# A chunk's first batch of maxima half a step forward, and the transposed maxima at the front of the next step

## The chip, the cores and the metric

The kernel runs on one core of a Trainium2 chip. Its time is the device time of one execution in microseconds (us). The core's engines run their own instruction streams and meet by semaphores: TensorE (PE, matmuls), VectorE (DVE), ScalarE (ACT), GpSimd (POOL) and SyncE (SP, which issues DMAs).

## The reference

A Perceiver-like net with 128 queries of width 256 and a context of 12,544 rows runs four layers, each with a cross attention over the context, a self attention and a feed-forward part. The change touches the cross attention of three of them (in code order L0, L1 and L3), which compute the same core:

```python
q = split_heads(x_q @ Wq + bq) * dp_scale      # 16 heads of 16, 128 queries
k = split_heads(x_kv @ Wk + bk)                # 12,544 keys
v = split_heads(x_kv @ Wv + bv)
attn = jnp.einsum('bhic,bhjc->bhij', q, k)
...
attn = jax.nn.softmax(attn, axis=-1)
o = jnp.einsum('bhij,bhjc->bhic', attn, v)
...
return o @ Wo + bo
```

L0 has a causal mask that touches only the last keys; L1 has a mask over the keys, filled with -1e8; L3 mixes scores of rotated and plain queries, which the kernel does by turning its queries once. L0's feed-forward part uses weights quantized to 4 bits in blocks of 32.

## The kernel before

The three cross attentions are one class. "First layer" is here L0 (about 20 to 430 us of the span), "masked layer" L1 (543 to 975 us), "third layer" L3 (1249 to 1660 us). The keys are taken in 49 chunks of 256, one per step; a softmax over so many keys is done with a running shift per query and head, which is updated once per block of four chunks.

A steady step s does on TensorE, in an order written out by hand in `tensor`:

- the K projection of chunk s (`pe_project`, L829), whose result ScalarE drains (in the masked layer VectorE, L1330) and GpSimd splits into a high and a low half (`split_keys`, L1222 and L1224);
- the exact scores of chunk s - 6 in eight "units" u0 to u7 (`pe_unit`, L910). Each goes to one of two PSUM banks and is drained by ScalarE's exponential (L1050);
- two batches of approximate scores of chunk s - 1 for the maxima (`pe_batch`, L861; in the masked layer with fill matmuls L856 ahead), d=0 for the first half of the heads and d=1 for the second. They use one set of four PSUM banks, so a batch waits until VectorE has reduced the one before (`reduce_batch`, L1288, two reduces a batch). In the first five steps the wait is by halves of a batch;
- the attends of chunk s - 7, probabilities times values (`pe_attend`, L946);
- the V projection of chunk s (L833).

In steps 5, 9, 13, ... a block of four chunks is "turned": VectorE's `update_shift` (L1297 to L1309) makes the new shift from the maxima and stages it at the end of the step before; TensorE transposes the stage (`pe_turned`, L921) into one of the two exponent banks; ScalarE drains it (`act_turned`, L1085); SP loads it into the queries (`load_shift`), and from it TensorE makes a factor (`pe_factor`, L930), by which VectorE rescales the sums a step later (L1318). The transpose stands between the attends and u3. In steps 0 to 4 no exact scores exist yet; step 5 has the first transpose between its K projection and its batches; step 6 begins the exact scores. From step 17 on VectorE in the first layer also runs two operations a step that dequantize feed-forward weights (L1251 to L1265), between its two reduces of the step. GpSimd splits contexts too (`split_context`, L1204 and L1207). Steps 49 to 55 have only exact scores, attends and what is left of the maxima.

The order of work on VectorE in a steady step is: keys (masked layer), reduce d=0, rescale if due, dequantize, reduce d=1, update_shift if due.

## Time and profile before

| | us |
|---|---|
| median of three runs | 1737.86 (1735.96 to 1740.72) |
| the profiled execution | 1728.72 |
| its span | 1726.9 |
| busy: TensorE, VectorE, ScalarE, GpSimd | 1569.3, 1021.3, 954.8, 697.5 |
| ordinary step, first and third layer | 7.93 |
| ordinary step, masked layer | 8.40 |

The times in the rows come from the profiled execution, which is 9.1 us below the median. In a timeline a row joins instructions of one line that follow each other; its length is from the first one's start to the last one's end, and matmul ends overlap the next start, since they are pipelined. The step lengths are read from start to start. In brackets stands how long the engine was idle before the row and what ended that.

### The profile page before, as it was taken

How to read it: one execution, taken by the hardware profiler on the slowest of the kernel's cores; microseconds unless marked ns; L12 is line 12 of the kernel's file. 1: busy time of each engine (PE TensorE's matmuls, PEld its weight loads, DVE VectorE, ACT ScalarE, POOL GpSimd, SP SyncE). 2: the span in 40 equal slices, each digit the busy share in tenths (PEclk: the TensorE clock that was granted, in tenths of full speed). 3: DMA queues.
4: the chain of work that ended last, by engine and by line, in shares of the span. 5: the costliest groups of instructions: out<-in, count | busy, mean ns of one | idle time of the engine just before them, and what ended most of it. 6: DMA issues, size and time to landing. Idle time of an engine off the chain costs nothing. (4 is left out here: it accounts for less than half of the span.)

```text
span 1726.9 us, 48550 instructions
## 1 busy us (share of the span) xinstructions
PE 1569.3 (91%) x19973; PEld 1362.8 (79%) x19973; DVE 1021.3 (59%) x1427; ACT 954.8 (55%) x1834; POOL 697.5 (40%) x625
## 2 busy tenths in 40 slices
PE   6999999999777999999999897987499999999965
PEld 5888888888556888888888686876388888888852
DVE  7667787774446877667766252013576666666622
ACT  4677777777313466666666522211167777777742
POOL 5655555551004655555553000000275555555202
PEclk9999999999977999999999998978699999999986
DMA  7665555554045676555554345590365555555430
GB/s 179 176 185 131 127 133 125 127 125 102 1 157 121 182 202 152 143 139 138 142 141 117 96 168 189 202 326 15 95 171 148 135 133 128 131 130 133 102 104 4
DMA packets 149245, 235.42 MB, mean 136 GB/s; under 512 B 24200, under 2 KB 64516, under 8 KB 148100
## 3 DMA queue, kind: packets, MB, share of 16 engines
q1 hardware_dynamic: 141090, 225.09, 49.8%
q10 hardware_dynamic: 7938, 7.23, 1.6%
q8 instruction: 161, 2.64, 0.6%
q14 instruction: 56, 0.46, 0.1%
HBM read 107.06 MB, written 0.23 MB: 62 GB/s over the span
## 5 line engine op out<-in xcount | busy, mean ns | idle before, releaser
L1288 DVE TENSOR_REDUCE L_xattn_maxima<-L_xattn_ps 128x4 f32<-128x1024 f32 x588 | 691.2, 1218 | 337.9 <-PE L_xattn_ps L861 334.1
L1050 ACT ACTIVATE L_xattn_p_ring<-L_xattn_ps 128x512 f32<-128x512 f32 x1176 | 677.6, 598 | 301.5 <-PE L_xattn_ps L910 286.1
L910 PE MATMUL L_xattn_ps<-L_xattn_q_packed,L_xattn_k_packed 128*128 128x256 f32 x2352 | 457.8, 298 | 8.6 <-ACT L_xattn_p_ring L1050 4.7
L910 PEld LDWEIGHTS L_xattn_ps<-L_xattn_q_packed,L_xattn_k_packed 128*128 128x128 f32 x2352 | 337.9, 190 | 65.0 <-issue 29.6
L946 PE MATMUL L_xattn_ps<-L_xattn_p_ring,L_xattn_v_ring 128*17 128x128 f32 x9408 | 289.3, 273 | 1.0 <-ACT L_xattn_p_ring L1050 1.0
L1222 POOL TENSOR_TENSOR L_xattn_k_ring<-L_xattn_k_full,consts 128x512 fp32r<-128x512 f32 x147 | 154.7, 1053 | 279.2 <-ACT L_xattn_k_full L1063 157.8
L829 PE MATMUL L_xattn_ps<-L_xattn_ctx_halves,L_xattn_w_halves 128*128 128x256 f32 x1764 | 261.5, 286 | 0.5 <-POOL L_xattn_ctx_halves L1207 0.4
L946 PEld LDWEIGHTS L_xattn_ps<-L_xattn_p_ring,L_xattn_v_ring 128*17 128x17 f32 x9408 | 242.4, 97 | 23.6 <-ACT L_xattn_p_ring L1050 1.6
L833 PE MATMUL L_xattn_ps<-L_xattn_w_halves,L_xattn_ctx_halves 128*128 128x256 f32 x1764 | 259.9, 285 | 0.0
L829 PEld LDWEIGHTS L_xattn_ps<-L_xattn_ctx_halves,L_xattn_w_halves 128*128 128x128 f32 x1764 | 233.7, 194 | 3.7 <-issue 1.8
L833 PEld LDWEIGHTS L_xattn_ps<-L_xattn_w_halves,L_xattn_ctx_halves 128*128 128x128 f32 x1764 | 232.6, 192 | 2.2 <-issue 0.4
L1204 POOL TENSOR_TENSOR L_xattn_ctx_halves<-L_xattn_ctx_chunk,consts 128x512 fp32r<-128x512 f32 x129 | 134.4, 1042 | 212.6 <-PE L_xattn_ps L833 123.5
L1207 POOL TENSOR_TENSOR L_xattn_ctx_halves<-L_xattn_ctx_chunk,L_xattn_ctx_halves 128x512 fp32r<-128x512 f32 x147 | 190.1, 1293 | 17.9 <-ACT L_xattn_ctx_halves L1128 7.7
L1224 POOL TENSOR_TENSOR L_xattn_k_ring<-L_xattn_k_full,L_xattn_k_ring 128x512 fp32r<-128x512 f32 x147 | 191.0, 1300 | 11.5
L861 PE MATMUL L_xattn_ps<-L_xattn_k_ring,L_xattn_q_hi 32*128 32x256 f32 x2352 | 148.9, 312 | 11.5 <-DVE L_xattn_maxima L1288 7.8
L861 PEld LDWEIGHTS L_xattn_ps<-L_xattn_k_ring,L_xattn_q_hi 32*128 32x128 f32 x2352 | 108.7, 186 | 44.5 <-issue 15.6
L1075 ACT ACTIVATE L_xattn_v_ring<-L_xattn_ps 128x512 f32<-128x512 f32 x147 | 88.0, 599 | 57.2 <-PE L_xattn_ps L833 37.0
L1063 ACT ACTIVATE L_xattn_k_full<-L_xattn_ps,weights 128x256 f32<-128x256 f32 x196 | 81.7, 472 | 12.8 <-PE L_xattn_ps L829 12.8
L233 POOL TENSOR_SCALAR L_attn_rstd<-L_attn_mean_var 128x1 f32<-128x1 f32 x4 | 0.9, 223 | 190.6 <-DVE L_attn_mean_var L222 190.6
L856 PE MATMUL L_xattn_ps<-L_xattn_fill_rows,L_xattn_fill_terms 2*128 2x512 f32 x392 | 52.2, 501 | 3.9 <-DVE L_xattn_maxima L1288 2.1
L1318 DVE TENSOR_TENSOR L_xattn_ps<-L_xattn_ps,L_xattn_factor 128x512 f32<-128x512 f32 x36 | 24.9, 691 | 50.7 <-PE L_xattn_ps L946 50.7
L1330 DVE SCALAR_TENSOR_TENSOR L_xattn_k_full<-L_xattn_ps,weights,L_xattn_mask_chunk 128x256 f32<-128x256 f32 x98 | 42.6, 475 | 1.4 <-PE L_xattn_ps L829 1.0
(365 smaller groups left out, 1109.2 us busy)
## 6 DMA issues: line engine op xcount, KB each, us to landing
L_xattn_k_packed<-L_xattn_k_ring SPq DMA_DIRECT2D x588, 128.0 KB, 2.4
L_xattn_ctx_chunk<-in_ctx_chunks SPq DMA_DIRECT2D x147, 256.0 KB, 3.2
L_xattn_k_packed<-L_xattn_k_ring SPq DMA_DIRECT2D x588, 64.0 KB, 2.1
L_ffn_W<-in_experts_W SPq DMA_DIRECT2D x16, 1024.0 KB, 12.8
L_xattn_mask_chunk<-L_xattn_mask ACTq DMA_DIRECT2D x49, 128.0 KB, 3.1
L_xattn_ctxT<-in_ctxT SPq DMA_DIRECT2D x7, 896.0 KB, 8.5
L_xattn_ctx<-in_ctx SPq DMA_DIRECT2D x7, 896.0 KB, 7.0
weights<-in_pack_L_attn SPq DMA_DIRECT2D x10, 512.0 KB, 4.3
```

The source lines that it names most:

```text
L829: last = pe.matmul(L.ps[:, KV_BANK, d * KEYS:(d + 1) * KEYS], wk[:, b, e, d * P:(d + 1) * P], x[:, a, e, :], start=start, stop=stop, skip_ ...
L833: last = pe.matmul(L.ps[:, self.v_bank(n), t * D:(t + 1) * D], x[:, a, e, t * P:(t + 1) * P], wv[:, b, e, :], start=start, stop=stop, skip ...
L861: last = pe.matmul(bank[:, r, k * KEYS:(k + 1) * KEYS], self.q_hi[own, 8 * d + 2 * r + k, :], self.k_ring[own, slot, 0, d, :], start=not s ...
L910: last = pe.matmul(L.ps[:, bank, d * 2 * S:(d + 1) * 2 * S], self.k_packed[s][:, quarter, d, half * P:(half + 1) * P], q[:, 2 * pair:2 * p ...
L946: last = pe.matmul(L.ps[q:q + DH + 1, ACC_BANK, col:col + S], self.v_ring[:, m % V_RING, half, h, :], self.p[t % P_RING][:, at, :], start= ...
L1050: act.activation(self.p[t % P_RING][:, 4 * quarter:4 * quarter + 4, :], L.ps[:, E_BANK[unit], :].rearrange("p (h n) -> p h n", n=S), ACT.Exp)\
L1075: act.activation(self.v_ring[:, n % V_RING, :, :, 0:DH].rearrange("p t h n -> p (t h) n"), L.ps[:, self.v_bank(n), :].rearrange("p (m n) - ...
L1204: pool.tensor_tensor(hi, self.ctx_chunk[c][:, :, :], wide(ones[:, 0:DC], KEYS), ALU.mult)\
L1207: pool.tensor_tensor(lo, self.ctx_chunk[c][:, :, :], hi.bitcast(F32), ALU.subtract)\
L1222: pool.tensor_tensor(hi, k[:, :, :], wide(ones[:, 0:DC], KEYS), ALU.mult).then_inc(L["k_hi_ready"], 1)
L1224: pool.tensor_tensor(lo, k[:, :, :], hi.bitcast(F32), ALU.subtract).then_inc(L["k_lo_ready"], 1)
L1288: dve.tensor_reduce(out[:, 4 * v:4 * v + 4], L.ps[:, M_BANK + 2 * v:M_BANK + 2 * v + 2, :] .rearrange("p b (k n) -> p (b k) n", k=2), AX_X ...
```

## The change

Each batch of maxima is issued half a step earlier: the middle of step s now holds d=1 of chunk s - 1, and the end of step s holds d=0 of the step's own chunk, behind its V projection. The batches are named by chunk instead of step. The transpose of a turning step moves from behind the attends to between the K projection and u1, on ScalarE ahead of u1. On VectorE update_shift moves from the end of the step before to behind that step's middle reduce, ahead of the rescaling and the dequantizing. In step 5 the order becomes: batch d=0 of chunk 4, K, transpose, batch d=1, V, and batch d=0 of chunk 5. Step 49 has one batch left, and the last block is turned in step 50 in place of 51.

```diff
 def turn_step(b):
-    return min(BLOCK * b + LAG - 1, NCHUNK + 2)
+    return min(BLOCK * b + LAG - 1, NCHUNK + 1)

 def turned_before(step):
-    return 3 if step < NCHUNK else 5
+    return 3 if step < LAG else 1 if step <= NCHUNK else 5

-    def pe_batch(self, pe, step, d):
-        n = step - 1
+    def pe_batch(self, pe, n, d):
...
-        for strips in ((0, 1), (2, 3)) if step < LAG else ((0, 1, 2, 3),):
+        for strips in ((0, 1), (2, 3)) if n < LAG - 1 else ((0, 1, 2, 3),):
...
             if step < LAG - 1:
-                self.pe_batch(pe, step, 0)
+                self.pe_batch(pe, step - 1, 0)
                 self.pe_project(pe, step, 0)
                 self.pe_project(pe, step, 1)
-                self.pe_batch(pe, step, 1)
+                self.pe_batch(pe, step - 1, 1)
...
             elif step == LAG - 1:
+                self.pe_batch(pe, step - 1, 0)
                 self.pe_project(pe, step, 0)
                 self.pe_project(pe, step, 1)
...
                 self.pe_turned(pe, b)
-                self.pe_batch(pe, step, 0)
+                self.pe_batch(pe, step - 1, 1)
                 self.pe_project(pe, step, 2)
                 self.pe_project(pe, step, 3)
-                self.pe_batch(pe, step, 1)
+                self.pe_batch(pe, step, 0)
             elif step < NCHUNK:
                 self.pe_project(pe, step, 0, 0, 4)
                 self.pe_unit(pe, m, 0)
                 self.pe_project(pe, step, 0, 4, 6)
                 self.pe_project(pe, step, 1)
+                if b is not None:
+                    self.pe_turned(pe, b)
                 self.pe_unit(pe, m, 1)
                 self.pe_unit(pe, m, 2)
-                self.pe_batch(pe, step, 0)
+                self.pe_batch(pe, step - 1, 1)
                 self.pe_attend(pe, m - 1, 0)
                 self.pe_attend(pe, m - 1, 1)
-                if b is not None:
-                    self.pe_turned(pe, b)
                 self.pe_unit(pe, m, 3)
...
                 self.pe_unit(pe, m, 6)
-                self.pe_batch(pe, step, 1)
+                self.pe_batch(pe, step, 0)
                 self.pe_unit(pe, m, 7)
             else:
                 self.pe_unit(pe, m, 0)
+                if step == NCHUNK:
+                    self.pe_turned(pe, b)
...
                 self.pe_unit(pe, m, 3)
-                self.pe_batch(pe, step, 0)
+                self.pe_batch(pe, step - 1, 1)
                 self.pe_attend(pe, m - 1, 1)
                 self.pe_unit(pe, m, 4)
-                if b is not None:
+                if step > NCHUNK and b is not None:
                     self.pe_turned(pe, b)
...
                 self.pe_attend(pe, m, 0)
-                self.pe_batch(pe, step, 1)
...
-            self.act_unit(act, m, 1)
-            self.act_drain_k(act, step)
-            self.act_unit(act, m, 2)
-            for u in range(3, 9):
+            for u in range(1, 9):
                 if u == turned_before(step) and b is not None:
                     self.act_turned(act, b)
...
                 if u < 8:
                     self.act_unit(act, m, u)
+                if u == 1:
+                    self.act_drain_k(act, step)
...
         for step in range(STEPS):
             b = block_turned(step + 1)
-            if step < LAG - 1:
-                self.reduce_batch(dve, step, 0)
+            if step < LAG:
+                self.reduce_batch(dve, step - 1, 0)
             if step:
                 self.masked_keys(dve, step)
-            if step >= LAG - 1:
-                self.reduce_batch(dve, step, 0)
+            self.reduce_batch(dve, step - 1, 1)
+            if b is not None:
+                self.update_shift(dve, o, b)
             if step >= BLOCK + LAG and (step - LAG) % BLOCK == 0:
                 self.rescale(dve, (step - LAG) // BLOCK)
             if self.dequantizing and step >= DEQUANTIZED_FROM:
                 for i in range(2):
                     self.dequantize(dve, o, 2 * (step - DEQUANTIZED_FROM) + i)
-            self.reduce_batch(dve, step, 1)
-            if b is not None:
-                self.update_shift(dve, o, b)
+            if step >= LAG - 1:
+                self.reduce_batch(dve, step, 0)
```

## Rows read from the trace of the kernel before

**Rows 1.** Page, busy time, share of the span, instructions of each engine.

```profile
PE 1569.3 (91%) x19973; PEld 1362.8 (79%) x19973; DVE 1021.3 (59%) x1427; ACT 954.8 (55%) x1834; POOL 697.5 (40%) x625
```

**Rows 2.** Windows view, an ordinary step (us, busy per engine (count), PEclk, DMA).

```profile
1579.00:1587.00 8.00, 8.00 (x123) 7.25 (x122) 4.78 (x5) 5.85 (x12) 4.70 (x5) 1.00 0.59 142
```

**Rows 3.** TensorE timeline, an ordinary step (start, length, operation, count).

```profile
1586.72 0.64 PE L829 MATMUL L_xattn_ps<-L_xattn_ctx_halves,L_xattn_w_halves 128*128 128x256 f32 x4
...
1588.40 0.64 PE L910 MATMUL L_xattn_ps<-L_xattn_q_packed,L_xattn_k_packed 128*128 128x256 f32 x4
...
1588.98 0.51 PE L861 MATMUL L_xattn_ps<-L_xattn_k_ring,L_xattn_q_hi 32*128 32x256 f32 x8
...
1591.87 0.88 PE L833 MATMUL L_xattn_ps<-L_xattn_w_halves,L_xattn_ctx_halves 128*128 128x256 f32 x6
...
1594.65 0.64 PE L829 MATMUL L_xattn_ps<-L_xattn_ctx_halves,L_xattn_w_halves 128*128 128x256 f32 x4
```

**Rows 4.** TensorE timeline, the turning step behind it.

```profile
1599.22 0.30 PE L921 MATMUL L_xattn_ps<-consts,L_xattn_stage 128*64 128x128 f32 x1
...
1600.22 0.87 PE L833 MATMUL L_xattn_ps<-L_xattn_w_halves,L_xattn_ctx_halves 128*128 128x256 f32 x6
...
1603.78 0.64 PE L829 MATMUL L_xattn_ps<-L_xattn_ctx_halves,L_xattn_w_halves 128*128 128x256 f32 x4
```

**Rows 5.** ScalarE timeline of that step; who waited before L921, whole span.

```profile
1599.56 0.27 ACT L1085 ACTIVATE L_xattn_stage_T<-L_xattn_ps 64x128 fp32r<-64x128 f32 x1 [0.98 <-PE L_xattn_ps L921]
...
  DVE L_xattn_stage L1309: 2.3, 10
```

**Rows 6.** TensorE and VectorE timelines, third layer, steps 5 and 6.

```profile
1271.31 0.30 PE L921 MATMUL L_xattn_ps<-consts,L_xattn_stage 128*64 128x128 f32 x1 [0.39 <-DVE L_xattn_shift L1303]
...
1274.57 0.50 PE L861 MATMUL L_xattn_ps<-L_xattn_k_ring,L_xattn_q_hi 32*128 32x256 f32 x4 [0.47 <-DVE L_xattn_maxima L1288]
...
1275.00 0.74 PE L829 MATMUL L_xattn_ps<-L_xattn_ctx_halves,L_xattn_w_halves 128*128 128x256 f32 x4
...
1279.09 0.51 PE L910 MATMUL L_xattn_ps<-L_xattn_q_packed,L_xattn_k_packed 128*128 128x256 f32 x2 [0.65 <-ACT L_xattn_p_ring L1050]
...
1271.08 0.17 DVE L1303 TENSOR_TENSOR L_xattn_shift<-L_xattn_stage 128x16 f32<-128x16 f32 x1
...
1272.16 4.62 DVE L1288 TENSOR_REDUCE L_xattn_maxima<-L_xattn_ps 128x4 f32<-128x1024 f32 x4 [0.91 <-PE L_xattn_ps L861]
```

**Rows 7.** Masked layer: step 5; fill and keys of a later step; windows view.

```profile
570.54 0.30 PE L921 MATMUL L_xattn_ps<-consts,L_xattn_stage 128*64 128x128 f32 x1 [2.11 <-DVE L_xattn_shift L1303]
...
575.43 0.71 PE L829 MATMUL L_xattn_ps<-L_xattn_ctx_halves,L_xattn_w_halves 128*128 128x256 f32 x4
...
705.68 0.51 PE L856 MATMUL L_xattn_ps<-L_xattn_fill_rows,L_xattn_fill_terms 2*128 2x512 f32 x4
...
707.14 0.88 DVE L1330 SCALAR_TENSOR_TENSOR L_xattn_k_full<-L_xattn_ps,weights,L_xattn_mask_chunk 128x256 f32<-128x256 f32 x2
...
570.80:574.30 3.50, 3.50 (x24) 3.22 (x24) 3.12 (x5) 0.27 (x1) 2.74 (x3) 0.51 0.26 66
```

**Rows 8.** VectorE and GpSimd timelines, the ordinary step of rows 3.

```profile
1589.52 2.35 DVE L1288 TENSOR_REDUCE L_xattn_maxima<-L_xattn_ps 128x4 f32<-128x1024 f32 x2 [0.68 <-PE L_xattn_ps L861]
...
1591.36 1.29 POOL L1224 TENSOR_TENSOR L_xattn_k_ring<-L_xattn_k_full,L_xattn_k_ring 128x512 fp32r<-128x512 f32 x1
...
1593.85 1.04 POOL L1204 TENSOR_TENSOR L_xattn_ctx_halves<-L_xattn_ctx_chunk,consts 128x512 fp32r<-128x512 f32 x1 [1.20 <-PE L_xattn_ps L833]
...
1594.41 2.36 DVE L1288 TENSOR_REDUCE L_xattn_maxima<-L_xattn_ps 128x4 f32<-128x1024 f32 x2 [2.54 <-PE L_xattn_ps L861]
```

**Rows 9.** VectorE and GpSimd timelines, an update in another turning step.

```profile
1400.48 1.06 DVE L1309 TENSOR_TENSOR L_xattn_stage<-L_xattn_shift,L_xattn_stage 128x16 f32<-128x16 f32 x1
...
1400.47 1.04 POOL L1222 TENSOR_TENSOR L_xattn_k_ring<-L_xattn_k_full,consts 128x512 fp32r<-128x512 f32 x1 [1.89 <-ACT L_xattn_k_full L1063]
```

**Rows 10.** Lines view, first layer, VectorE, 180 to 400 us (busy, mean ns).

```profile
L1259 DVE TENSOR_TENSOR weights<-weights,L_xattn_block_scale 128x512 f32<-128x512 f32 x8 | 7.6, 946 | 0.1
```

More of the change, by code:

```diff
@@ L1277, in turn_queries, with reduce_batch @@
         o.after(dve.tensor_tensor(self.qT[:, :, :], self.qT[:, :, :], self.qT_swapped[:, :, :], ALU.add))
-    def reduce_batch(self, dve, step, d):
-        n = step - 1
+    def reduce_batch(self, dve, n, d):
         if not 0 <= n < NCHUNK:
```

## The prediction

> **What bounds the kernel now.** I read the page's busy times first: TensorE is busy 91% of the span, VectorE 59%, ScalarE 55% and GpSimd 40% [rows 1]. The page's chain gives no engine more than 1%, so the stages have to be read one by one. The windows view of an ordinary step in the third attention layer shows TensorE busy 8.00 of 8.00 us at granted clock 1.00, with VectorE at 4.78 and ScalarE at 5.85 [rows 2]. The order of TensorE's instructions is therefore the time of a steady step. It lasts 1594.65 − 1586.72 = 7.93 us [rows 3], and a step that only swaps two of its parts stays at 7.93.
>
> Every fourth step also turns a block of maxima. The one behind lasts 1603.78 − 1594.65 = 9.13 us [rows 4], 1.20 more. Part of that is the transpose (L921) and the exponent-bank wait behind it: from the transpose to the V projection 1.00 us [rows 4], where two units and a change to the next kind of matmul take 1588.98 − 1588.40 = 0.58 in an ordinary step [rows 3]. So the transpose costs about 0.42; the other 0.78 is the factor matmuls, which stay. Why it costs that: ScalarE drains the transpose 0.34 after it starts, for 0.27 [rows 5], and the second unit behind it needs that bank again. Ahead of the transpose PE waits for the staged maxima 2.3 us in 10 turning steps together [rows 5].
>
> The other place is the warm-up. In step 5 VectorE's maxima, not TensorE, end last: four reduces take 4.62 us without a break, and TensorE's last batch there waited 0.47 for one of them [rows 6].
>
> **The change part by part.** The total number of batches, transposes, reduces and updates is the same. Four things get a price.
>
> *Step 5, three batches in place of two.* Third layer: the update's last operation ends at 1271.08 + 0.17 = 1271.25 [rows 6]. Before, the first batch came behind the transpose and VectorE waited 0.91 for it [rows 6]; in the new order the batch of chunk 4 stands ahead of K, so VectorE runs on at once. The four reduces then end at 1271.25 + 4.62 = 1275.87. The new third batch, d=0 of chunk 5, needs all four banks free and so starts behind them; a batch's slot on PE is 1275.00 − 1274.57 = 0.43 [rows 6]. K of step 6 starts at 1276.4 where it started at 1275.00: +1.4. The first layer runs the same code here and is taken the same: +1.4. Masked layer: the transpose waited 2.11 for the update and started at 570.54 [rows 7], so the update ended near 570.5; + 4.62 of reduces, + 0.88 for the masked keys that now stand between them [rows 7] with about 0.2 for the fill rows, + 0.43, + about 0.3 for the four fill matmuls (0.51 by their row, most of it overlapped [rows 7]) = 576.9, against 575.43 [rows 7]: about +1.6 (1.1 without the fill's two parts). Sum **+4.4**. Bounds: 0.5 a layer (the new batch's slot alone, if the reduces find cover), 1.5; and 0.5 more in the masked layer, 4.9.
>
> *The transpose at the front.* In its new place it stands between K and units 1 and 2, which a batch follows. It starts where unit 1 did; unit 2 reuses its bank 0.66 later (0.34 + 0.27 and the semaphore, as now), and the batch follows 0.44 behind: 1.10 against 0.58 [rows 3], so 0.52 a turning step, 0.10 more than now. Ten steady turning steps in each of three layers: +2.8 to +3. Against it stands the wait for the staged maxima, 2.3 us at most [rows 5]: the update now runs behind the middle reduce of the step before and is done long ahead. I take −1.0, since part of that wait overlaps the drain of the attends. Together **+1.8** (+0.5 to +3). ScalarE's K drain moves behind the transpose's 0.27 and stays covered, because the keys' high halves are ready by 1591.36 (where the low half's row begins) [rows 8] and the batch that now needs them in the same step comes where the last batch stood, whose reduce began at 1594.41 [rows 8]. SP issues the shift's load earlier in the step, and the context load queued behind it with it; POOL's split of the next context waits for PE's V, not for that load [rows 8]: nothing.
>
> *The update ahead of the weights' operations.* Behind the middle reduce, which ends at 1589.52 + 2.35 = 1591.87, the update takes seven small operations (0.17 each [rows 6], about 1.5 with the gaps). There GpSimd is at work: L1224 from 1591.36 for 1.29 and L1204 from 1593.85 for 1.04 [rows 8]. Such a meeting has a row: the update's last subtraction took 1.06 instead of 0.17 while L1222, begun 0.01 earlier, ran 1.04 [rows 9]. In the second and third layers this is covered, 1591.87 + 1.5 + 0.9 = 1594.27 against the reduce at 1594.41 [rows 8]. In the first layer the dequantizing operations stand behind the update and ahead of that reduce. The reduce may end no later than the batch that needs its banks: 1588.98 + 7.93 = 1596.91 against 1594.41 + 2.36 = 1596.77, a slack of 0.14, and 0.66 with the transpose now ahead of that batch. Seven update steps meet a pair of operations of up to 0.95 each (L1259, mean 946 ns [rows 10]). At best nothing is late; at worst an overrun of some 0.7 each, 5 us. I take half, 0.36 × 7 = **+2.5**: the longest pair alone goes 0.2 past the room (1591.87 + 1.5 + 1.9 = 1595.27 against 1594.41 + 0.66 = 1595.07), and a meeting adds up to 0.9, while the short pairs leave room.
>
> The Trainium skill ("SBUF — State Buffer", section "Who interferes with whom") says the pair of ports that VectorE shares with GpSimd is an exclusive lock, held for a whole instruction, and that a VectorE operation with two SBUF inputs contends. The 1.06 agrees with it; the rule speaks against moving the update to where GpSimd is busy, and taken for every such meeting it gives the third rival below.
>
> *The tail.* Step 49 has one batch instead of two, 0.43 less a layer, and block 12 is turned in step 50 instead of 51, among units that wait for ScalarE anyway. Bounds −0.43 and +0.3 (the transpose's 0.42, partly in such waits, and less of the batch): **−0.2** a layer, −0.6.
>
> Sum: 4.4 + 1.8 + 2.5 − 0.6 = **+8.1 us**. The profiled execution took 1728.72 us (span 1726.9), 9.1 below the median 1737.86 of the runs shown; the sum is on the former, and I put it on the median unscaled: 1737.86 + 8.1 = **1746.0**. A measurement of this kernel can tell about 0.3%, 5.2 us, from no change.
>
> **The rivals.**
> 1. *The warm-up's cost is hidden.* Unit 4 of step 6 waited 0.65 for ScalarE's exponentials [rows 6]; if step 6 can absorb the later start, or the third batch finds its banks earlier, the 4.4 goes: 8.1 − 4.4 = +3.7, 1741.6, within 0.3%. Against it: ScalarE's run itself starts with step 6.
> 2. *The bank wait goes.* At the front the drain of the transpose might find ScalarE idle and units in other banks; then the transpose costs only its own slot, about 0.15 as half of its 0.30 [rows 4], 30 × (0.15 − 0.52) = −11.1: 8.1 − 11.1 = −3.0, 1734.9. This is the one that ends not slower, and it does so if unit 2 starts under 0.4 after the transpose. Against it: two banks serve all units, and the order of bank use around the transpose is the same as now. With the warm-up hidden too it would be 1730.5, faster by 0.4%.
> 3. *The port lock meets every update in the first layer*: +5 instead of +2.5, 1748.5.
> 4. *The clock falls in the warm-ups.* In the masked layer's step 5, behind the 2.11 wait, the granted clock was 0.51, that is 1.2 GHz, for 3.5 us [rows 7]; TensorE's wait ahead of the third batch, 1.4 us by the sum above, could bring this to the other layers. Half of 3.5 us lost at most in each: +1.75 × 3, 1751. The Trainium skill ("TensorE: Matmul & The Clock Gate", section "Why this matters for your kernels") says idle gaps between bursts send the clock back to half, which agrees with that row.
> 5. *Nothing measurable happens*, as the steady step is bound by the same matmuls: 1737.9.
>
> **How the numbers follow.** Forecast 0.50 (1743 to 1748.5), rival 1 0.20, rival 2 0.06, rival 3 0.10, rival 4 0.08, rival 5 0.06. The range, with the bounds of the terms: low 1.5 + 0.5 + 0 − 1.3 is +0.7, 1738.5; high 4.9 + 3 + 5 + 0.9 is +13.8, 1751.5. It leaves out rivals 2 and 5 and part of 4, about 0.16. Slower by over 0.3% (above 1743.1): 0.47 of the forecast, rivals 3 and 4, 0.65. Within: rival 1, most of 2, 5 and a rest, 0.32. Faster (under 1732.6): 0.03.
>
> **What would show it.** K of step 6 at 1.4 us later behind the same update; a VectorE row of four reduces without the 0.91 ahead; turning steps of 9.2 (third layer) with the 0.66 between the transpose and unit 2, and no waits of L921 for L1309; L861 waiting for L1288 in the first layer from 180 us on, absent in the third; ordinary steps at 7.93 still. The prediction is wrong if ordinary steps change their length, if the transpose's bank wait is gone, or if step 6 ends where it ended.

## The result, and the profile after

| | before | changed |
|---|---|---|
| median, 13 runs each | 1737.86 | 1744.65 (1739.18 to 1749.03) |
| ratio to before, 95% interval | | 1.0035 [1.002, 1.005] |
| a second comparison, 19 and 10 runs | 1739.52 | 1745.62, 1.0037 [1.0018, 1.0057] |
| the profiled execution, its span | 1728.72, 1726.9 | 1748.1, 1746.2 |

The change makes the kernel slower by 6.8 us by the medians; 8.1 were forecast. The two profiled executions differ by 19.4, which is not the size of the change: the first profile of the kernel before is the shortest execution of it on record, and that of the changed one is among its longer. So the sizes below are read from the lengths of steps, which repeat from profile to profile. The lines of the file have moved by one: L860 is the batch (L861 before), L909 the units (L910), L920 the transpose (L921), L1287 the reduces (L1288), L1086 ScalarE's drain of the transpose (L1085).

Windows view of the changed kernel, an ordinary stretch of the third layer (us, busy time per engine with its count, granted clock, DMA share, GB/s):

```profile
1606.20:1614.20 8.00, 8.00 (x122) 7.25 (x122) 6.32 (x12) 5.85 (x12) 4.73 (x5) 1.00 0.57 129
```

TensorE is busy 8.00 of 8.00 at full clock as in [rows 2], and ordinary steps keep 7.93. So the steady order of the batches is worth nothing, one way or the other; the change is in the turning steps, in the warm-up (steps 5 and 6) and in one stretch of the first layer.

TensorE timeline of the changed kernel, a turning step of the third layer (start, length, operation, count, and idle time with its releaser):

```profile
1614.27 0.64 PE L829 MATMUL L_xattn_ps<-L_xattn_ctx_halves,L_xattn_w_halves 128*128 128x256 f32 x4
...
1615.94 0.27 PE L920 MATMUL L_xattn_ps<-consts,L_xattn_stage 128*64 128x128 f32 x1
1615.99 0.47 PE L909 MATMUL L_xattn_ps<-L_xattn_q_packed,L_xattn_k_packed 128*128 128x256 f32 x2
1616.66 0.47 PE L909 MATMUL L_xattn_ps<-L_xattn_q_packed,L_xattn_k_packed 128*128 128x256 f32 x2 [0.20 <-ACT L_xattn_stage_T L1086]
1617.07 0.51 PE L860 MATMUL L_xattn_ps<-L_xattn_k_ring,L_xattn_q_hi 32*128 32x256 f32 x8
...
1623.51 0.64 PE L829 MATMUL L_xattn_ps<-L_xattn_ctx_halves,L_xattn_w_halves 128*128 128x256 f32 x4
```

From the transpose to the batch 1617.07 - 1615.94 = 1.13 us (1.10 forecast), and the second unit waits for ScalarE's drain of the same bank; it starts 0.72 behind the transpose. The step is 9.25 long, where [rows 4] had 9.13 and the steps of that kind in the kernel before lay at 9.13 to 9.21.

TensorE and VectorE timelines of the changed kernel, step 5 of the third layer:

```profile
1288.83 0.27 PE L920 MATMUL L_xattn_ps<-consts,L_xattn_stage 128*64 128x128 f32 x1
1289.97 0.50 PE L860 MATMUL L_xattn_ps<-L_xattn_k_ring,L_xattn_q_hi 32*128 32x256 f32 x4 [0.86 <-DVE L_xattn_maxima L1287]
1291.01 0.50 PE L860 MATMUL L_xattn_ps<-L_xattn_k_ring,L_xattn_q_hi 32*128 32x256 f32 x4 [0.54 <-DVE L_xattn_maxima L1287]
1291.44 1.70 PE L833 MATMUL L_xattn_ps<-L_xattn_w_halves,L_xattn_ctx_halves 128*128 128x256 f32 x12
1293.36 0.51 PE L860 MATMUL L_xattn_ps<-L_xattn_k_ring,L_xattn_q_hi 32*128 32x256 f32 x8 [0.22 <-DVE L_xattn_maxima L1287]
1293.92 0.71 PE L829 MATMUL L_xattn_ps<-L_xattn_ctx_halves,L_xattn_w_halves 128*128 128x256 f32 x4
...
1287.38 0.97 DVE L1301 SCALAR_TENSOR_TENSOR L_xattn_stage<-L_xattn_maxima,L_xattn_stage 128x16 fp32r<-128x16 f32 x1
1288.39 0.18 DVE L1302 TENSOR_TENSOR L_xattn_shift<-L_xattn_stage 128x16 f32<-128x16 f32 x1
1288.60 4.62 DVE L1287 TENSOR_REDUCE L_xattn_maxima<-L_xattn_ps 128x4 f32<-128x1024 f32 x4
```

The four reduces follow the update without the 0.91 of [rows 6]. From the update's end (1288.57) to K of step 6 it is 1293.92 - 1288.57 = 5.35 us, before 1275.00 - 1271.25 = 3.75: +1.60, and 1.4 was forecast. The same difference is +1.60 in the first layer of the second profile (5.36 against 3.76).

The same two events in the masked layer, VectorE and TensorE timelines: the kernel before (its K of step 6 is in [rows 7]), then the second profile of the changed kernel:

```profile
569.36 1.12 DVE L1303 TENSOR_TENSOR L_xattn_shift<-L_xattn_stage 128x16 f32<-128x16 f32 x1
```

```profile
573.86 1.15 DVE L1302 TENSOR_TENSOR L_xattn_shift<-L_xattn_stage 128x16 f32<-128x16 f32 x1
...
581.95 1.22 PE L829 MATMUL L_xattn_ps<-L_xattn_ctx_halves,L_xattn_w_halves 128*128 128x256 f32 x4
```

Before, 575.43 - 570.48 = 4.95; changed, 581.95 - 575.01 = 6.94: +2.0.

VectorE, GpSimd and TensorE timelines of the changed kernel, the first layer, where step 37 begins:

```profile
305.30 0.18 DVE L1308 TENSOR_TENSOR L_xattn_stage<-L_xattn_shift,L_xattn_stage 128x16 f32<-128x16 f32 x1
305.51 0.69 DVE L1259 TENSOR_TENSOR weights<-weights,L_xattn_block_scale 128x512 f32<-128x512 f32 x1
306.24 1.15 DVE L1261 TENSOR_SCALAR weights<-weights 128x512 f32<-128x512 f32 x1
307.42 2.36 DVE L1287 TENSOR_REDUCE L_xattn_maxima<-L_xattn_ps 128x4 f32<-128x1024 f32 x2
...
305.66 1.44 POOL L1204 TENSOR_TENSOR L_xattn_ctx_halves<-L_xattn_ctx_chunk,consts 128x512 fp32r<-128x512 f32 x1 [1.27 <-PE L_xattn_ps L833]
...
308.14 0.27 PE L920 MATMUL L_xattn_ps<-consts,L_xattn_stage 128*64 128x128 f32 x1
...
309.93 0.51 PE L860 MATMUL L_xattn_ps<-L_xattn_k_ring,L_xattn_q_hi 32*128 32x256 f32 x8 [0.59 <-DVE L_xattn_maxima L1287]
```

Update and weights' operations stand one behind the other up to 307.42, the reduce ends at 309.78, and the batch waits 0.59 for it. This step takes 9.91. Steps 21, 25, 33, 37, 41 and 45 of the first layer take 9.44, 9.54, 9.77, 9.91, 9.79 and 9.91 where the other turning steps take 9.25: 58.36 - 55.50 = 2.9 us. Not all of it is of the change, since in the kernel before the batch of step 25 waited for a reduce too. Its row there, in TensorE's timeline:

```profile
206.00 0.51 PE L861 MATMUL L_xattn_ps<-L_xattn_k_ring,L_xattn_q_hi 32*128 32x256 f32 x8 [0.37 <-DVE L_xattn_maxima L1288]
```

That step took 9.55 to 9.57 in three profiles of the kernel before and 10.56 in the other. Without it five steps are left, 48.82 - 46.25 = 2.6 us (2.5 forecast).

### The profile page after: what moved, and what is told of

It reads as the page before. It is cut to its first block and busy times, and to the rows that moved or that the text cites. A ratio compares the mean times of both kernels' runs of the same rounds, so it can differ in the third digit from the quotient of the medians.

```text
span 1746.2 us, 48535 instructions
## 1 busy us (share of the span) xinstructions
PE 1585.0 (91%) x19965; PEld 1378.9 (79%) x19973; DVE 1019.8 (58%) x1427; ACT 952.1 (55%) x1834; POOL 698.7 (40%) x625
## 5 line engine op out<-in xcount | busy, mean ns | idle before, releaser
L1287 DVE TENSOR_REDUCE L_xattn_maxima<-L_xattn_ps 128x4 f32<-128x1024 f32 x588 | 691.6, 1219 | 339.3 <-PE L_xattn_ps L860 336.4
L909 PE MATMUL L_xattn_ps<-L_xattn_q_packed,L_xattn_k_packed 128*128 128x256 f32 x2352 | 459.8, 299 | 11.9 <-ACT L_xattn_stage_T L1086 6.1
L909 PEld LDWEIGHTS L_xattn_ps<-L_xattn_q_packed,L_xattn_k_packed 128*128 128x128 f32 x2352 | 336.4, 190 | 74.5 <-issue 49.0
L1204 POOL TENSOR_TENSOR L_xattn_ctx_halves<-L_xattn_ctx_chunk,consts 128x512 fp32r<-128x512 f32 x129 | 135.2, 1048 | 191.1 <-PE L_xattn_ps L833 187.7
L860 PE MATMUL L_xattn_ps<-L_xattn_k_ring,L_xattn_q_hi 32*128 32x256 f32 x2352 | 150.5, 313 | 13.8 <-DVE L_xattn_maxima L1287 11.5
L860 PEld LDWEIGHTS L_xattn_ps<-L_xattn_k_ring,L_xattn_q_hi 32*128 32x128 f32 x2352 | 109.5, 186 | 47.6 <-issue 18.6
## 6 DMA issues: line engine op xcount, KB each, us to landing
L_ffn_W<-in_experts_W SPq DMA_DIRECT2D x16, 1024.0 KB, 12.8
```

The lines of the kernel that those rows point to most:

```text
L860: last = pe.matmul(bank[:, r, k * KEYS:(k + 1) * KEYS], self.q_hi[own, 8 * d + 2 * r + k, :], self.k_ring[own, slot, 0, d, :], start=not s ...
L909: last = pe.matmul(L.ps[:, bank, d * 2 * S:(d + 1) * 2 * S], self.k_packed[s][:, quarter, d, half * P:(half + 1) * P], q[:, 2 * pair:2 * p ...
L1204: pool.tensor_tensor(hi, self.ctx_chunk[c][:, :, :], wide(ones[:, 0:DC], KEYS), ALU.mult)\
L1287: dve.tensor_reduce(out[:, 4 * v:4 * v + 4], L.ps[:, M_BANK + 2 * v:M_BANK + 2 * v + 2, :] .rearrange("p b (k n) -> p (b k) n", k=2), AX_X ...
```

## The experiments

Each kernel is the changed one with the edit shown, unless it says otherwise. Verdicts rest on the lengths of steps in the profiles; times stand beside them.

**The transpose between the attends**

```diff
+    return 3 if step < NCHUNK else 1 if step == NCHUNK else 5     # turned_before
...
-                if b is not None:
-                    self.pe_turned(pe, b)
                 self.pe_unit(pe, m, 1)
                 self.pe_unit(pe, m, 2)
                 self.pe_batch(pe, step - 1, 1)
                 self.pe_attend(pe, m - 1, 0)
+                if b is not None:
+                    self.pe_turned(pe, b)
                 self.pe_attend(pe, m - 1, 1)
```

> The changed kernel with one part altered: in a steady turning step the transpose stands between the two halves of the attends (on ScalarE between units 2 and 3), where the units ahead of it are drained and about 1 us of attends stands behind it. Theory (the transpose's price is the wait for its exponent bank, 0.53 of the 1.13 us from it to the batch): the wait is covered, a turning step falls from 9.25 to about 8.85 (its slot of 0.1 to 0.2 and the factor's 0.78 stay), 30 turning steps give -12 us against the changed kernel: about 1733, some 0.3% under the kernel before. Rival (the price is TensorE's own, two changes of the kind of matmul): turning steps stay at 9.1 to 9.25, time 1741 to 1745.

TensorE timeline of this run, a turning step of the third layer:

```profile
1586.09 1.07 PE L945 MATMUL L_xattn_ps<-L_xattn_p_ring,L_xattn_v_ring 128*17 128x128 f32 x32
1587.09 0.30 PE L920 MATMUL L_xattn_ps<-consts,L_xattn_stage 128*64 128x128 f32 x1
1587.32 1.07 PE L945 MATMUL L_xattn_ps<-L_xattn_p_ring,L_xattn_v_ring 128*17 128x128 f32 x32
1588.31 0.74 PE L909 MATMUL L_xattn_ps<-L_xattn_q_packed,L_xattn_k_packed 128*128 128x256 f32 x4
```

Measured: turning steps 9.14 (third layer) and 9.62 (masked), 8.85 expected: a miss. No bank is waited for, yet from the first attend to unit 3 it takes 1588.31 - 1586.09 = 2.22 against 1.87 for the attends in one piece in an ordinary step: 0.35, of which 0.23 go by from the transpose to the next matmul. Another 0.07 stands ahead of the middle batch (see the next run). So between the attends the transpose has a price of its own, 0.35, without any wait for a bank. In the first layer the six long steps got longer by 0.36 each (9.81 to 10.27): in step 37 the batch starts 3.46 behind the step's begin in both runs, when the late reduce has ended, and the transpose now adds its 0.35 behind that wait, where it stood ahead of it. Time 1748.99, 1.0064 [1.0044, 1.0084].

**The transpose in its old place**

```diff
+    return 3 if step < NCHUNK else 1 if step == NCHUNK else 5     # turned_before
...
-                if b is not None:
-                    self.pe_turned(pe, b)
                 self.pe_unit(pe, m, 1)
...
                 self.pe_attend(pe, m - 1, 0)
                 self.pe_attend(pe, m - 1, 1)
+                if b is not None:
+                    self.pe_turned(pe, b)
                 self.pe_unit(pe, m, 3)
```

> The changed kernel with only the transpose put back behind the attends, as in the kernel before; batches and update stay moved. Theory: turning steps of the second and third layers return from 9.25 and 9.71 to 9.13 and 9.60, -0.11 each, 30 times: -3 us, about 1741.5; with the transpose no longer ahead of the batch that waits for the delayed reduce, the first layer's turning steps from step 33 on become longer (the room shrinks from 0.66 to 0.14), up to +0.5 each in four or five. Rival (the front place costs nothing, the 0.11 is from the moved batches): 9.25 stays.

TensorE timeline of this run, third layer: unit 1 and the middle batch of an ordinary step, then the last batch of that step and the same two rows of the turning step behind it; and VectorE's reduces of that last batch:

```profile
1545.44 0.64 PE L909 MATMUL L_xattn_ps<-L_xattn_q_packed,L_xattn_k_packed 128*128 128x256 f32 x4
1546.04 0.51 PE L860 MATMUL L_xattn_ps<-L_xattn_k_ring,L_xattn_q_hi 32*128 32x256 f32 x8
...
1550.91 0.51 PE L860 MATMUL L_xattn_ps<-L_xattn_k_ring,L_xattn_q_hi 32*128 32x256 f32 x8
...
1553.36 0.64 PE L909 MATMUL L_xattn_ps<-L_xattn_q_packed,L_xattn_k_packed 128*128 128x256 f32 x4
1554.03 0.51 PE L860 MATMUL L_xattn_ps<-L_xattn_k_ring,L_xattn_q_hi 32*128 32x256 f32 x8
...
1551.53 2.35 DVE L1287 TENSOR_REDUCE L_xattn_maxima<-L_xattn_ps 128x4 f32<-128x1024 f32 x2 [0.75 <-PE L_xattn_ps L860]
```

Measured: turning steps 9.21 to 9.22 (one 9.33) and 9.68 to 9.69, not 9.13 and 9.60. So putting the transpose back gains 0.03 to 0.04 and not 0.11. The other 0.07 stands ahead of the middle batch, which starts 0.67 behind unit 1 in the turning step (1554.03 - 1553.36) and 0.60 in the ordinary one. In the trace the reduce ahead of it starts 0.62 behind its batch (1551.53 - 1550.91), with the update ahead of it on VectorE, where ordinary steps have 0.54 (1589.52 - 1588.98 in [rows 3] and [rows 8]); it ends at 1553.88, and the batch starts 0.15 later. In the changed kernel the same 0.07 is covered by the transpose's bank wait. Why the reduce starts later behind the update is not shown. The first layer's six steps rise to 9.82 to 10.33, as expected of the smaller room. Time 1750.75, 1.0075 [1.0048, 1.0101]; 1741.5 was expected.

**The third batch in step 6**

```diff
                 self.pe_project(pe, step, 3)
-                self.pe_batch(pe, step, 0)                 # end of step 5
...
+                if step == LAG:                            # behind unit 1
+                    self.pe_batch(pe, step - 1, 0)
...
+                if step == LAG:                            # behind unit 5
+                    self.pe_batch(pe, step - 1, 1)
...
                 self.pe_unit(pe, m, 7)
+                if step == LAG:
+                    self.pe_batch(pe, step, 0)
```

VectorE's reduces follow in the same order.

> The changed kernel with only the warm-up altered: step 5 ends with its V projection, and step 6 takes three batches (chunk 5's two behind units 1 and 5, chunk 6's first behind unit 7). Theory (the warm-up's loss is the wait of step 6 behind VectorE's four reduces, 1.4 us in each layer, and the new idle time on TensorE that goes with it): from the transpose to step 6's first K 3.7 us or less instead of 5.09 in the third layer, step 6 at most 0.45 longer, no stretch at half clock around step 6 in the first and third layers; -3 us or more over three layers, about 1741. Rival (VectorE's chain of reduces is what counts, wherever the batches stand): step 6 or 7 gets longer by the 1.4 and the time stays at 1744.7.

TensorE and VectorE timelines of this run, third layer, steps 6 and 7:

```profile
1299.43 0.72 PE L829 MATMUL L_xattn_ps<-L_xattn_ctx_halves,L_xattn_w_halves 128*128 128x256 f32 x4 [0.78 <-ACT L_xattn_v_ring L1083]
...
1307.92 0.51 PE L860 MATMUL L_xattn_ps<-L_xattn_k_ring,L_xattn_q_hi 32*128 32x256 f32 x8 [1.15 <-DVE L_xattn_maxima L1294]
...
1302.06 2.36 DVE L1294 TENSOR_REDUCE L_xattn_maxima<-L_xattn_ps 128x4 f32<-128x1024 f32 x2 [4.58 <-PE L_xattn_ps L860]
```

A miss, and the rival's way or worse: 1756.24, 1.011 [1.0078, 1.0143]. K of step 6 came no earlier (5.35 behind the update in the first layer): without the third batch it waits 0.78 for ScalarE's drain of V in all three layers. VectorE then idled 4.58, and step 6 took 8.92 instead of 7.2 and step 7 8.27 instead of 7.93 (first and third layer); the last batch of step 6 waits 1.15 for the reduces. So the third batch was standing partly under a wait that is there anyway, and moving it into step 6 costs 2.1 us a layer more there.

**Dequantizing behind the reduce**

```diff
+            if step >= LAG - 1 and b is not None:
+                self.reduce_batch(dve, step, 0)
             if self.dequantizing and step >= DEQUANTIZED_FROM:
                 for i in range(2):
                     self.dequantize(dve, o, 2 * (step - DEQUANTIZED_FROM) + i)
-            if step >= LAG - 1:
+            if step >= LAG - 1 and b is None:
                 self.reduce_batch(dve, step, 0)
```

> The changed kernel with one order altered on VectorE in the first layer: in the steps with an update (one in four) the two dequantizing operations stand behind the reduce of d=0 instead of ahead of it. Theory (queueing: update and a long pair together don't fit ahead of the reduce): the first layer's turning steps of 9.46 to 9.91 return to 9.25, about -2.9 us in that layer, the time about 1742. Rival (the port lock: every update there is longer because GpSimd works beside it): they stay at 9.4 or more, since the update stands where it stood.

VectorE and TensorE timelines of this run, the same step of the first layer:

```profile
305.17 2.36 DVE L1287 TENSOR_REDUCE L_xattn_maxima<-L_xattn_ps 128x4 f32<-128x1024 f32 x2 [0.81 <-PE L_xattn_ps L860]
307.44 0.68 DVE L1259 TENSOR_TENSOR weights<-weights,L_xattn_block_scale 128x512 f32<-128x512 f32 x1
308.16 0.43 DVE L1261 TENSOR_SCALAR weights<-weights 128x512 f32<-128x512 f32 x1
...
308.14 0.51 PE L860 MATMUL L_xattn_ps<-L_xattn_k_ring,L_xattn_q_hi 32*128 32x256 f32 x8
```

As expected: the batch waits for nothing, the six steps take 9.25 (the last of them 9.40), and the layer from K of step 6 to its last exponential takes 388.5 where the second profile of the changed kernel has 391.1. The update stands where it stood, beside GpSimd, so the update alone makes nothing late. This run doesn't part the queue from the meeting with GpSimd, because the edit also takes the weights' operations away from GpSimd's L1204. The trace of the changed kernel does. In four of the five steps the last weights' operation ahead of the reduce began while L1204 ran (us; "alone" is the same operation with no GpSimd operation beside it, as in this run):

```
step  operation  alone  there  the step is longer by
33    L1259      0.69   1.46   0.52
37    L1261      0.43   1.15   0.66
41    L1263      0.43   1.30   0.54
45    L1265      0.69   1.41   0.66
```

Each was lengthened by 0.72 to 0.87, which is more than the step lost. So the queue alone would have fitted in these four steps, and the meeting makes them late; in step 21, where no weights' operation was lengthened (0.69 and 0.69), the queue alone costs 0.19. Time 1743.95, 1.0036 [1.0018, 1.0054]: by the median 0.7 less than the changed kernel's first, 1.7 less than its second, too little to tell the 2.6 to 2.7 us of the steps from nothing.

**The transpose inside the K projection**

```diff
                 self.pe_project(pe, step, 0, 4, 6)
-                self.pe_project(pe, step, 1)
                 if b is not None:
                     self.pe_turned(pe, b)
+                self.pe_project(pe, step, 1)
                 self.pe_unit(pe, m, 1)
```

> The changed kernel with one part altered: in a steady turning step the transpose stands ahead of the second half of the K projection (0.72 us of matmuls of the same kind), not behind it. With the transpose between the attends a turning step took 9.15 and the transpose cost 0.36 of PE's own time there, with no bank wait at all: 0.23 to the next matmul and 0.13 to change the kind of matmul. Theory (at the front the price is the bank wait, which the rest of K can cover, and there is no change of kind): the transpose then costs 0.12 to 0.23, turning steps fall from 9.25 to 8.85 to 8.95 in the third layer and from 9.71 to about 9.35 in the masked layer. Rival (the price of 0.4 to 0.5 is the transpose's own slot in any place): they stay at 9.1 or more.

TensorE timeline of this run, a turning step of the third layer:

```profile
1565.14 0.27 PE L920 MATMUL L_xattn_ps<-consts,L_xattn_stage 128*64 128x128 f32 x1
1565.17 0.96 PE L829 MATMUL L_xattn_ps<-L_xattn_ctx_halves,L_xattn_w_halves 128*128 128x256 f32 x6
1565.96 0.65 PE L909 MATMUL L_xattn_ps<-L_xattn_q_packed,L_xattn_k_packed 128*128 128x256 f32 x4
1566.55 0.51 PE L860 MATMUL L_xattn_ps<-L_xattn_k_ring,L_xattn_q_hi 32*128 32x256 f32 x8
```

Turning steps 8.79 to 8.81 (third layer, one 8.87) and 9.27 (masked, the last 9.56): 0.44 less than in the changed kernel, a little more than expected. From K's second half to the batch there is no wait left. 8.80 - 7.93 - 0.78 (the factor) leaves 0.09 for the transpose. So at the front the price was the bank wait. In the first layer five steps stay at 9.45 to 9.91 (21, 25, 33, 37 and 45), since their batch still waits for the late reduce. Time 1731.02, one execution.

**The gradual warm-up**

Step 5 runs as in the kernel before (K, transpose, first batch, V, second batch), step 6 has chunk 5's batches behind units 2 and 6, step 7 chunk 6's behind units 2 and 4, and step 8 three batches:

```diff
+                if step == LAG + 2:                        # behind K's first half
+                    self.pe_batch(pe, step - 1, 0)
...
                 self.pe_attend(pe, m - 1, 0)
+                if step == LAG + 2:
+                    self.pe_batch(pe, step - 1, 1)
...
+                if step >= LAG + 2:                        # behind unit 6
+                    self.pe_batch(pe, step, 0)
```

> The changed kernel with the warm-up altered: step 5 in the order of the kernel before with two batches, and the half step is made up over steps 7 and 8 (chunk 6's second batch behind unit 4; step 8 takes three batches). Theory (the warm-up's loss is that VectorE must reduce one batch more before step 7, at 3.04 us a batch where its load leaves 1.85 us a step free): from the update's end to step 6's first K 3.76 us in the third layer where the changed kernel has 5.35; steps 6 to 8 together at most 0.6 longer than now; about -1.1 us in the first and third layer, less in the masked one, and no half clock in step 5 or 6 there. Rival (the transition costs the same 1.4 us wherever it is made): steps 7 to 9 grow by 1.4.

VectorE and TensorE timelines of this run, the masked layer's step 8:

```profile
603.74 0.88 DVE L1340 SCALAR_TENSOR_TENSOR L_xattn_k_full<-L_xattn_ps,weights,L_xattn_mask_chunk 128x256 f32<-128x256 f32 x2 [3.08 <-PE L_xattn_ps L829]
...
607.22 0.50 PE L855 MATMUL L_xattn_ps<-L_xattn_fill_rows,L_xattn_fill_terms 2*128 2x512 f32 x4 [2.06 <-DVE L_xattn_maxima L1298]
```

A miss in its sum. The update to step 6's K is 3.75 again and nothing falls to half clock there in the first and third layers, but steps 7 and 8 take 8.46 and 8.96 where they took 7.93 each: +1.56 for 1.60 saved. In the masked layer step 8 takes 13.1 instead of 8.4, since the masked keys stand ahead of the first reduce on VectorE and wait 3.08 for K; that part is this edit's own fault. Time 1749.04, one execution. Together with the third batch in step 6 this makes the rival likely: in three orders of the warm-up, one batch more ahead of time costs about 1.6 us or more, once a layer.

**The three together**

> The three alterations together: transpose inside the K projection, gradual warm-up, dequantizing behind the reduce in update steps. Theory: against the changed kernel -0.3 in 30 turning steps (-9), -3.0 in the first layer's overruns, -2 to -4 in the warm-ups; by the steps' lengths 1 to 5 us under the kernel before, about 1735. Rival (transpose's own slot): turning steps stay and it comes to 1741 to 1744.

The diffs of the transpose inside K, the gradual warm-up and the dequantizing behind the reduce, in one kernel: 1731.94 in 10 runs, 0.9959 [0.9934, 0.9985], faster than the kernel before. Turning steps 8.80 to 8.81 in the first layer (the last 8.90), 9.27 to 9.28 in the masked one (the last 9.55); that layer keeps the 13.1 of its step 8.

**The changed kernel again** (no edit)

> The changed kernel itself once more, to have a second profile of it and a second comparison. By the steps' lengths it should be some 8 to 12 us slower (turning steps +3, overruns +2.9, warm-ups +5, tails -0.5, the rest the clock in the warm-ups); if the first comparison's +6.8 is the whole of it, 1744 to 1746 beside a kernel before of 1738 to 1740. Turning steps should repeat at 9.25 and 9.71 to 0.02; the stretch between the first and the masked layer is expected near 99.5 or 107 us, by when the clock falls.

1745.62, 1.0037 [1.0018, 1.0057]. Turning steps 9.25 and 9.72 again, the six of the first layer 9.41 to 9.91 again, the update to K of step 6 5.36, 6.94 and 5.36.

**The best version**

The diffs of the transpose inside K and of dequantizing behind the reduce, in one kernel; the warm-up stays as changed.

> The changed kernel with the transpose inside the K projection and the dequantizing behind the reduce in update steps; the warm-up stays as changed, since the gradual one cost 1.56 over steps 7 and 8 where it saved 1.6, and 4.6 in the masked layer. By the steps' lengths: first layer's steady part -3.0 against the run with the transpose inside K alone, masked layer about 1 us less than with the gradual warm-up; 1 to 3 us under the 1731.9 of the three together, about 1729.5, 0.5% under the kernel before. If instead the gradual warm-up is worth something in the clock of the layer: 1732 to 1734.

1725.95 in 5 runs, 0.9944 [0.9921, 0.9967]: 12.8 us under the kernel before, better than expected. Its interval overlaps that of the three together, so by the times the two are not told apart; by the steps, turning steps take 8.80 to 8.91 and 9.26 to 9.27 (the last 9.54), and the masked layer is 1.6 us shorter than with the gradual warm-up.

**The kernel before, three more profiles**

> The kernel before once more, for a second profile. Its first profiled execution (1728.72) is the shortest on record of it, and the sum of the steps' differences against the changed kernel is 11 to 12 us where the medians differ by 6 to 7. Theory (the steps repeat, and the missing 5 us are in places where the clock falls at one moment or another, so mostly in the stretches between the layers and in the early warm-up steps): the steady parts repeat to 0.5 us (388.1, 404.5, 384.7), and the rest is longer than in the first profile by about 5 to 13. Rival (the steady steps themselves vary): turning steps of 9.3 or ordinary ones of 8.0 in the third layer.

> The same kernel before, for a third profile: the steady parts are expected to repeat to 0.5 us, and the stretch between the first and the masked layer to be near 99.5 or near 107, by where the clock falls.

> The kernel before once more. Over three profiles its three layers sum to 1286 to 1288 us, the changed kernel's to 1298 to 1299, +11.3, while the medians differ by 6 to 7; the rest of the span lies between 440 and 447 in either. Most timed executions of the kernel before are at 1738 to 1743. Theory (the missing 4 to 5 us are in the stretches between the layers, by where the clock falls there): if this execution lands at 1738 to 1743, its layers sum to 1286 to 1288 and its rest to 449 or more. Rival (the kernel before has slower steady steps in most executions than in the profiles seen): its layers sum to 1290 or more.

From the first K to the last exponential of each layer (us), summed, and the rest of the span:

```
                      first  masked  third    sum   rest   time
before, 1st profile  424.56  444.42 417.37  1286.4 440.5  1728.7
before, 2nd          426.01  443.71 418.48  1288.2 443.7  1733.7
before, 3rd          424.61  444.50 417.38  1286.5 447.3  1735.6
before, 4th          424.97  447.04 418.18  1290.2 448.2  1740.2
changed, 1st         429.72  448.61 420.43  1298.8 447.4  1748.1
changed, 2nd         429.42  448.05 420.44  1297.9 440.2  1740.0
```

The steady parts from step 6 on repeat to 0.5 us but for one wait in the first layer of the second profile (388.1, 389.2, 388.2, 388.2) and the masked layer of the fourth (404.5, 404.6, 404.5, 406.7). The rest of the second and third is 3.2 and 6.8 longer than that of the first, where 5 to 13 was expected. The fourth, at 1740.2, fits neither expectation alone: its rest is 448.2, near the 449 of the theory, and its layers are 1290.2, the rival's bound, but by steps 5 and 6 of its masked layer (9.12 and 8.88), not by steady steps.

## Why the prediction was right

The kernel is slower, and by about as much as forecast: 6.8 and 6.1 us against 8.1. Going through its terms, as differences of repeated steps:

- **Step 5**, +4.4 forecast: +1.6, +2.0 and +1.6, **5.2**. The mechanism is as told: VectorE goes on at once, and the third batch and K follow its fourth reduce. The rows that the prediction adds come to 1.3, 1.3 and 1.5 (1275.87 + 0.43 is 1276.30; 576.9 - 575.43 is 1.5), 0.1 less a layer than it took; the measured sizes are larger because the batch starts 0.14 behind the last reduce and step 6's K 0.56 behind the batch, not 0.43. What the prediction did not see is a second wait under the first: with the batch taken away K waits 0.78 for ScalarE's drain of V. Rival 1, that the cost is covered or given back, is out: step 6 took 7.2 as before at full clock, and two other orders of the warm-up cost as much or more.
- **The transpose**, +1.8 forecast: the ten turning steps together went from 96.26 to 97.14 in the masked layer and from 91.57 to 92.43 in the third (means of four and of two profiles), and in the first layer, without the overruns of the next term, they became 0.5 longer: +0.9, +0.9 and +0.5, **2.2**. The price was right (1.13 against 1.10), and it is 0.1 a step over the 9.13 of the kernel before. What it is set off against was right in size, but only partly for the reason given: no transpose of a steady step waits for the stage any more, yet in the first layer from step 21 on the turning steps took 9.21 before, because there the reduce behind the weights' operations started 0.07 later, and that 0.07 now lies under the bank wait.
- **The update ahead of the weights**, +2.5 forecast: **+2.6**, in five steps of 0.19 to 0.66 and not seven of 0.36. Rival 3, that the meeting with GpSimd decides, is half true: not every update runs into it, and the update alone made nothing late, but in four of the five steps it was the lengthened weights' operation that made the reduce late. So the prediction had both parts, and its half-way price was partly luck.
- **The tail**, -0.6 forecast: -0.07, -0.3 and -0.09 from the first profiles, **-0.5**.

Together 5.2 + 2.2 + 2.6 - 0.5 = 9.5, a little over the 8.1. The medians say 6.8 and 6.1, with intervals that reach to 8.7 and 9.9. Some 3 us lie between the steps and the medians, and they are not settled. Part of it is which executions were profiled: the four of the kernel before average 1734.6, 3.3 under its median of 1737.86, and the two of the changed kernel 1744.1, 0.6 under its 1744.65, so the profiles differ by 9.5 as the steps do. Executions whose mean granted clock was 0.945 or more are 6.5 apart (median 1733.6 of 11 of the kernel before, 1740.1 of 8 of the changed one). So that the median lies as near the forecast as it does is partly luck; that the kernel is slower, and by which parts, is not.

Rival 4, a fall of the clock in the warm-ups, came in part. In the masked layer it falls in either kernel, but in the changed order it mostly lasts longer: of seven profiles with the changed kernel's step 5, third batch included, six have 6.8 us at half clock, and step 6 takes 8.3 to 8.4 in them; the first profile of the changed kernel has 3.4 us, and 6.96. The kernel before has 3.4 us in three of four profiles, and step 6 takes 6.7 to 6.9; in the fourth 10.2, and 8.88. That is about 1.4 us which none of the four terms holds. In the first and third layers the clock fell in steps 5 to 6 in four of the 14 such warm-ups, for 3.4 or 6.8 us, and made the two steps together 1.1 to 3.2 longer: the first layer of the first profile of the changed kernel is one (47.82 to 51.23 us, step 6 8.10 long instead of 7.2). In the eight of the kernel before it fell in none. So in these two layers it is a chance in each execution, and no run shows how large; in the masked layer it came nearly every time.

Rival 2 was priced with the right mechanism in the wrong place: at the front the bank wait does not go by itself (unit 2 starts 0.72 behind the transpose, not under 0.4), but the transpose a few matmuls earlier, with half of K behind it, makes it go, and the price came down to 0.09, under the 0.15 of the prediction.

## What to carry to other kernels

A step that needs another engine's answer before its buffer is free costs the round trip, not its own slot: put it where enough matmuls of the same kind follow before the buffer is needed again (in this kernel 0.55 at the front and 0.09 ahead of half the K projection; between the attends, with no bank wait, 0.35). Producing a batch earlier in a pipeline with one set of buffers had to be paid once in each warm-up: three orders were tried, and each cost about 1.6 us a layer or more. Before moving a short chain of operations on an engine, add up what is queued between it and the next deadline, and look at what runs on the other engines where the queue is pushed to: 2.6 us came from operations of another layer that happened to stand there, most of it where they now met GpSimd. And compare the same step before and after: one of the six long steps was long already.

## What the runs showed of the hardware

The stretch between the first and the masked layer holds the same work in all kernels, yet takes 99.3 to 99.6 us in six of the 14 profiles and 103.6 to 107.8 in the others. Windows view of it, in the kernel before:

```profile
436.08:535.55 99.47, 68.17 (x401) 51.64 (x390) 42.69 (x88) 19.20 (x36) 5.11 (x13) 0.83 0.23 79
```

in the changed kernel, first profile:

```profile
441.33:547.95 106.62, 77.19 (x399) 61.23 (x390) 42.77 (x88) 19.19 (x36) 5.10 (x13) 0.72 0.21 73
```

and in the changed kernel, second profile:

```profile
441.20:540.70 99.50, 68.02 (x402) 51.78 (x390) 42.70 (x88) 19.19 (x36) 5.10 (x13) 0.83 0.23 79
```

VectorE's 88 instructions are busy 42.7 us in all three, TensorE's 400 take 9 us longer at a mean granted clock of 0.72 than at 0.83. The two profiles of one kernel differ as much as the kernels do, so this is not of the change. It alone makes some 7 us, as much as the change, in a program whose ordinary steps repeat to 0.02.

The masked layer's step 6 shows the same inside a layer. Windows views of the second profile of the changed kernel, and of the fourth of the kernel before:

```profile
579.20:585.90 6.70, 6.43 (x37) 5.84 (x35) 4.36 (x6) 1.33 (x3) 5.92 (x6) 0.50 0.87 222
```

```profile
575.80:586.00 10.20, 10.20 (x66) 9.04 (x66) 6.52 (x10) 2.56 (x5) 7.62 (x7) 0.50 0.67 164
```

The clock is at 0.50, 1.2 GHz, behind a step in which TensorE waits for the maxima, and stays there while TensorE is busy for 6.43 of 6.70 and 10.20 of 10.20 us. Four matmuls of the K projection took 1.22 us there (the row at 581.95 above) and 0.64 at full clock [rows 3]. In the other profiles of the kernel before it was there for 3.4 us [rows 7].

Short operations of VectorE show the meeting with GpSimd too: one of 128x16 took 0.97 in step 5 of the third layer (L1301, its row is above) while GpSimd's L1204 had begun 0.10 earlier and ran 1.04, where it takes 0.18 elsewhere; the same operation took 0.91 in the kernel before. It goes both ways: in step 37 L1204 took 1.44 instead of 1.04, with VectorE's L1259 begun 0.15 ahead of it.
